# Two of three context loads moved to a second DMA queue, and five lengths of TensorE's filler work changed, in an eight-core fused two-layer cross-attention

## The chip, the cores and the metric

The kernel runs as one program on the 8 cores of one Trainium2 chip, each core on its own four of the 32 batch entries. No core talks to another. The metric is device microseconds (us) of the slowest core; the time given is the median of the runs.

## The reference, cut to what matters

```
# layer 0, one head, per batch entry: x (56 x 256), ctx (1500 x 128)
memory_proj = ctx @ W_mem.T
attn  = softmax(x @ memory_proj.T / sqrt(256))
mc    = attn @ memory_proj
gate  = sigmoid([x, mc] @ W_gate.T + b_gate)
x     = rmsnorm(x + gate * mc) * norm_w
# layer 1, 16 heads of 64
q     = layernorm(x) @ Wq / 8;   k, v = split(ctx @ Wkv)
x     = x + tanh(attn_gate) * softmax(where(mask, q @ k.T, min)) @ v @ Wo
x     = x + tanh(ff_gate) * gelu(layernorm(x) @ W1) @ W2
```

All arithmetic is fp32. The inputs that matter for the change are x and W_mem (together the first load) and the context.

## The kernel before

A core's four batch entries are worked as two halves (h = 0, 1) of two entries; the rows of a half, padded to 64 per entry, fill 128 partitions. Layer 0 multiplies x by W_mem once (`queries0`), so that the scores of a half are a product of that and the transposed context, in three ranges of 500 keys (c = 0, 1, 2). The transposed context of half 1 is loaded (`ctxT`); that of half 0 is made on the chip: `turn(c)` transposes range c of the loaded context (`ctx`) on TensorE, ScalarE and VectorE (`turned_in`, lines 381 and 588) copy one batch entry each out of PSUM, and `scores0(0, ...)` (line 879) multiplies. Layer 0 of half 0 then goes through softmax, contexts, gate and norms; layer 1 runs 28 tiles of attention in a software pipeline (`fast`), and a last stage does the output projection and the feed-forward part.

Every engine has its instructions in an order written by hand; semaphores join them. All large loads are issued on SyncE's DMA queue, in the order of first use: `pack1` (x and W_mem, 384 KB, needed by `queries0`), `mrow` (the mask, which VectorE reduces to a flag that ScalarE's queue sends back to memory at line 540), the three ranges of `ctx` of half 0 (512 KB each, needed by `turn(0)`, `turn(1)`, `turn(2)`), then `pack2`, `pack3`, `pack4`, `ctxT` and the weights.

TensorE's list holds filler matmuls that compute nothing that is used: 128 x 128 products of a constant tile `warm` (the memory of `yd`) into a PSUM bank that is overwritten later. `warm_up` (line 836) issues WARM of them at the start, `keep_busy(bank, count)` (line 841) issues `count` of them at four places. One fp32 filler stands as two matmul records in the trace, so `x20` is ten fillers. The order around the change, of TensorE:

```python
            warm_up()
            queries0()
            keep_busy(7, 10)
            turn(0)
            pe.wait_ge(v_q0, 1)
            keep_busy(6, 4)
            turn(1)
            scores0(0, (0,))
            turn(2)
```

Later, between `scores0(1)` and `queries1(0, 0)` (layer 1's queries of half 0, line 952), stands `rows1(0)` (line 939), which transposes the normalised rows `ya` that VectorE writes at line 643; ScalarE (line 409) and VectorE (line 653) turn its result into `lnT`, which `queries1` reads. Fillers stand ahead of `rows1(0)` and behind it.

Of the kernel before, what the change touches and what calls it, by code (L numbers as in the profile page):

```python
# [17 lines left out]
def xattn_kernel(nc, xt_wmem, gate_w, gate_rows_in, rows, ctxt_in, ctx_in, mask, mask_last, wq_in_d, wkt_in_d, wv_in_d, wo_in_d, w1_in_d,  # L18
# [27 lines left out]
    FIRST = [GROUPS[u][0] * QT + GROUPS[u][1][0] for u in range(len(GROUPS))]  # L46
    RING = 8
    LEAD = 4
    WARM = 7
    TB = 3  # L50
    NEG = -3.4028234663852886e38
    EPS0, EPS1 = 1e-6, 1e-5
# [1 line left out]
    with ExitStack() as stack:  # L54
        def sb(name, shape, dt=fp32):
            return stack.enter_context(nc.sbuf_tensor(name, shape, dt))
# [6 lines left out]
        def sem(name):  # L63
            return stack.enter_context(nc.semaphore(name))
# [29 lines left out]
        ctx = sb("ctx", [128, HALVES, 3, J, 4, E])  # L94
# [76 lines left out]
        ctx_arrived = [[sem(f"ctx_arrived{h}{c}") for c in range(3)] for h in range(HALVES)]  # L171
# [59 lines left out]
        @block.sync  # L231
        def _(sp):
            def load(dst, src, arrived):
                sp.dma_start(dst, src).then_inc(arrived, 16)

            def load_ctxT(c):
                load(ctxT[:, 1, c].rearrange("p j m -> p (j m)"), ctxt_in[1, c], ctxT_in[c])

            def load_ctx(h, c):
                load(ctx[:, h, c].rearrange("p j t e -> p (j t e)"), ctx_in[h, c], ctx_arrived[h][c])  # L240

            load(pack1[:, :], xt_wmem, pack1_in)
            load(mrow[:, :], mask, mrow_in)
            for c in range(3):
                load_ctx(0, c)
            load(pack2[:, :], gate_w, pack2_in)
            load(pack3[:, :], gate_rows_in, pack3_in)
            load(pack4[:, :], rows, pack4_in)
            for c in range(3):
                load_ctxT(c)  # L250
            for k in range(2):
                load(wq[:, k].rearrange("p t n -> p (t n)"), wq_in_d[k], wq_in[k])
            load(wkT[:, :, :], wkt_in_d, wk_in)
            sp.dma_start(mask_u8.rearrange("p b m -> p (b m)"),
                         bass.AP(mask_last.tensor, mask_last.offset, [[0, 128], [1, NB * CH]])).then_inc(mask_in, 16)
            for c in range(3):
                load_ctx(1, c)
            load(wv[:, :, :], wv_in_d, wv_in)
            load(wo[:, :, :], wo_in_d, wo_in)

            sp.wait_ge(pe_s0, 3 * HALVES)
            sp.wait_ge(p_cT, HALVES)
            load(w2, w2_in_d, w2_in)

            sp.wait_ge(pe_q, 2 * HALVES)
            load(w1[:, :, :], w1_in_d, w1_in)
            for h in range(HALVES):
                sp.wait_ge(v_out, h + 1)
                sp.dma_start(out[h], yd[:, h, :]).then_inc(out_st, 16)
            sp.wait_ge(out_st, 16 * HALVES)  # L270
# [93 lines left out]
        def _(act):  # L364
# [97 lines left out]
            def hidden_in(h):  # L462
                for k in range(2):
                    act.wait_ge(pe_h, 2 * h + k + 1)
                    nc.scalar.activation(
                        h1T[:, h, 4 * k:4 * k + 4, :, 0:S],
                        ps[:, W1B[h][k], 0:4 * T].rearrange("p (k j s) -> p k j s", k=4, j=J),
                        ACT.Gelu).then_inc(a_gelu, 1)
# [62 lines left out]
            def last_stage():  # L531
# [2 lines left out]
                rows2_in(1)  # L534
                hidden_in(1)

            act.wait_ge(p_const, 2)
            nc.scalar.activation(first_exp[:, :], ones[:, 0:1], ACT.Exp)
            act.wait_ge(v_flag, 1)
# [289 lines left out]
        def _(pe):  # L829
            mm, tr = nc.tensor.matmul, nc.tensor.transpose  # L830

            def warm_up():

                pe.wait_ge(v_warm, 1)
                for _ in range(WARM):
                    mm(ps[:, 7, 0:128], warm[:, :], warm[:, :], start=True, stop=True)  # L836

            def keep_busy(bank, count):

                for _ in range(count):  # L840
                    mm(ps[:, bank, 0:128], warm[:, :], warm[:, :], start=True, stop=True)  # L841

            def queries0():
                pe.wait_ge(pack1_in, 16)
                for t in range(DT):
                    ins = mm(ps[:, 6, 0:HALVES * 128], wmem[:, t, :], xT[:, t, :], start=(t == 0), stop=(t == DT - 1))
                ins.then_inc(pe_q0, 1)
# [8 lines left out]
            def turn(c):  # L856
                pe.wait_ge(p_const, 1)
                pe.wait_ge(ctx_arrived[0][c], 16)
                if c == 2:
                    pe.wait_ge(v_cT, 1)  # L860
                    pe.wait_ge(a_cTj, 1)
                for j in range(J):
                    for t in range(4):
                        ins = tr(turned(c, j)[:, t * KP:(t + 1) * KP], keys_of(j, 4 * c + t), ident[0:KP, 0:KP])
                ins.then_inc(pe_cT, 1)

            def scores0(h, chunks=(0, 1, 2)):

                pe.wait_ge(v_q0, 1)
                if h:  # L870
                    pe.wait_ge(v_wz, 2)
                for c in chunks:
                    if h:
                        pe.wait_ge(ctxT_in[c], 16)
                    else:
                        pe.wait_ge(v_cT, c + 1)
                        pe.wait_ge(a_cTj, c + 1)
                    for j in range(J):
                        ins = mm(ps[SP * j:SP * j + SP, SET[h] + c, 0:BANK0],  # L879
                                 q0T[:, h * 128 + SP * j:h * 128 + SP * j + SP],  # L880
                                 ctxT[:, h, c, j, :], start=True, stop=True)
                    ins.then_inc(pe_s0, 1)
# [59 lines left out]
            def rows1(h):  # L942
                pe.wait_ge(v_hat, h + 1)
                rows_T(HATB[h], h).then_inc(pe_hatT, 1)

            def queries1(h, k):
                pe.wait_ge(wq_in[k], 16)
                pe.wait_ge(v_lnT, h + 1)
                pe.wait_ge(a_lnT, h + 1)
                for i in range(4):  # L950
                    for t in range(DT):
                        ins = mm(ps[:, QB[h][k], i * T:(i + 1) * T], wq[:, k, t, i * 128:(i + 1) * 128],  # L952
                                 lnT[:, t, :], start=(t == 0), stop=(t == DT - 1))
                ins.then_inc(pe_q, 1)
# [204 lines left out]

            warm_up()  # L1160
            queries0()
            keep_busy(7, 10)
            turn(0)
            pe.wait_ge(v_q0, 1)
            keep_busy(6, 4)
            turn(1)
            scores0(0, (0,))
            turn(2)
# [8 lines left out]
            contexts0_T(0)  # L1177
            projections0(0)
            scores0(1)
            keep_busy(2, 8)  # L1180
            rows1(0)
            keep_busy(2, 3)
            queries1(0, 0)
            queries1(0, 1)
            absorb(0, 0)
# [82 lines left out]
```

## Time and profile before

| | before |
|---|---|
| median of 3 runs | 123.52 us (123.15 to 123.89) |
| the profiled execution, its own time | 123.13 us |
| its span on the slowest core, core 5 | 121.3 us |
| spans of the eight cores | 120.2 to 121.3 us |
| TensorE (PE) busy | 114.7 us, 95% of the span |
| VectorE (DVE) busy | 70.9 us, 58% |
| ScalarE (ACT) busy | 60.2 us, 50% |
| GpSimd (POOL) busy | 19.6 us, 16% |
| granted TensorE clock, mean of the span | 1.000 on core 5 |
| the chain of work that ended last | TensorE for 79% of the span, VectorE for 13% |

The time of the execution is 1.8 us more than the span, which runs from the first to the last instruction. PEld is TensorE's loading of weights, which lies beside its matmuls. SPq and ACTq are the DMA-issuing instructions of SyncE and ScalarE. A busy TensorE is not proof of useful work here: the fillers count as busy.

### The profile page before, as it was taken

To read this page: it belongs to the slowest core of one execution; us is meant where nothing else is said; L and a number is where in the kernel's file an instruction comes from. 1 tells how busy PE (TensorE), PEld (TensorE's weight loads), DVE (VectorE), ACT (ScalarE), POOL (GpSimd) and SP (SyncE) were. 2 spreads that over 40 slices of the span, in tenths; PEclk is the share of its full clock that TensorE was granted. 3 is DMA by queue.
4 is the path that set the end of the run, shared out by engine and by line. 5 is a ranking of instruction groups with operands and counts; after the bars stand their busy time and mean duration, and the time that the engine had idled before them with its cause. 6 is when DMAs were issued, how large, how long until landed. Compare 5 with 4: busy or idle time off the path is not lost.

```text
span 121.3 us, 2379 instructions; the slowest of 8 cores (120.2 to 121.3 us)
## 1 busy us (share of the span) xinstructions
PE 114.7 (95%) x866; PEld 100.2 (83%) x866; DVE 70.9 (58%) x209; ACT 60.2 (50%) x151; POOL 19.6 (16%) x31
## 2 busy tenths in 40 slices
PE   6999999899999999899998999999999999997991
PEld 6897479539988886799997989999999798986980
DVE  0524645265538999988679899966969610033001
ACT  4003464113593856276597787849474531901110
POOL 3000054128990150410000000000002000020000
PEclk9999999999999999999999999999999999999999
DMA  4999999999647000000081000000000000001001
GB/s 116 210 296 293 313 301 308 375 381 348 224 68 289 5 0 5 0 0 0 0 311 41 0 0 0 8 0 0 0 0 0 5 0 0 0 0 43 14 8 46
DMA packets 3344, 12.16 MB, mean 100 GB/s; under 512 B 380, under 2 KB 768, under 8 KB 2944
## 3 DMA queue, kind: packets, MB, share of 16 engines
q1 hardware_dynamic: 3320, 11.96, 30.6%
q8 instruction: 8, 0.13, 0.4%
q14 instruction: 8, 0.07, 0.2%
q10 hardware_dynamic: 8, 0.00, 0.0%
HBM read 11.70 MB, written 0.26 MB: 99 GB/s over the span
## 4 chain that ended last, share of the span: by engine, by line
PE 79%; DVE 13%; issue 4%; ACT 2%; DVEq 0%; ACTq 0%
PE ps L1043 6%; PE ps L952 6%; PE ps L1051 6%; PE ps L841 5%; PE ps L906 5%; PE ps L990 5%; PE ps L879 5%; PE ps L1027 4%; PE ps L979 4%; PE ps L1003 3%; PE ps L1019 3%; PE ps L1005 3%; PE ps L1004 3%; DVE ctxT L673 3%; PE ps L836 3%
## 5 line engine op out<-in xcount | busy, mean ns | idle before, releaser
L434 ACT ACTIVATE ctxT<-ctxT,cmin 128x375 f32<-128x375 f32 x28 | 17.1, 610 | 4.8 <-DVE cmin L673 4.3
L690 DVE TENSOR_TENSOR pT_lo<-ps,pT_hi 125x384 fp32r<-125x384 f32 x28 | 15.5, 553 | 4.9 <-ACT pT_hi L441 4.7
L673 DVE CUSTOM_DVE_ANT_0 ctxT<-ps,mbias 128x375 f32<-128x375 f32 x28 | 15.1, 541 | 1.6 <-PE ps L981 1.1
L441 ACT ACTIVATE pT_hi<-ps 125x384 fp32r<-125x384 f32 x28 | 13.6, 487 | 3.0 <-PE ps L990 3.0
L990 PE MATMUL ps<-ident,ctxT 128*125 128x128 f32 x84 | 13.7, 274 | 0.1
L684 DVE TENSOR_SCALAR ctxT<-ctxT,rsum 128x375 f32<-128x375 f32 x28 | 12.6, 450 | 1.0
L990 PEld LDWEIGHTS ps<-ident,ctxT 128*125 128x125 f32 x84 | 12.6, 186 | 0.5 <-DVE ctxT L684 0.3
L979 PE MATMUL ps<-cT_hi,q_hi 128*128 128x376 f32 x28 | 11.6, 413 | 0.6 <-DVE cmin L673 0.5
L1003 PE MATMUL ps<-pT_hi,cn_hi 125*128 125x256 f32 (+1 forms) x36 | 11.8, 328 | 0.0
L1004 PE MATMUL ps<-pT_lo,cn_hi 125*128 125x256 f32 (+1 forms) x36 | 10.8, 300 | 0.0
L1005 PE MATMUL ps<-pT_hi,cn_lo 125*128 125x256 f32 (+1 forms) x36 | 10.8, 300 | 0.0
L316 POOL TENSOR_SCALAR small<-mv 128x1 f32<-128x1 f32 x2 | 0.5, 228 | 55.5 <-DVE mv L638 55.5
L981 PE MATMUL ps<-cT_hi,q_lo 128*128 128x376 f32 x28 | 9.3, 334 | 0.0
L980 PE MATMUL ps<-cT_lo,q_hi 128*128 128x376 f32 x28 | 9.3, 334 | 0.0
L446 ACT ACTIVATE oT<-ps 128x256 f32<-128x256 f32 (+1 forms) x12 | 5.0, 420 | 8.2 <-PE ps L1005 8.2
L1043 PE MATMUL ps<-ffT,w_shared 128*128 128x112 f32 x64 | 7.8, 277 | 0.7 <-DVE ffT L653 0.7
L1043 PEld LDWEIGHTS ps<-ffT,w_shared 128*128 128x128 f32 x64 | 7.4, 192 | 1.1 <-issue 0.9
L952 PE MATMUL ps<-lnT,w_shared 128*128 128x112 f32 x64 | 7.7, 276 | 0.0
L1027 PE MATMUL ps<-wo,vT 128*128 128x256 f32 x32 | 7.6, 380 | 0.0
L841 PEld LDWEIGHTS ps<-yd 128*128 128x128 f32 x50 | 6.7, 210 | 1.0 <-issue 0.8
L952 PEld LDWEIGHTS ps<-lnT,w_shared 128*128 128x128 f32 x64 | 7.4, 192 | 0.1
L1051 PE MATMUL ps<-ctxT,vT 128*128 128x256 f32 x32 | 7.2, 380 | 0.0
(112 smaller groups left out, 215.3 us busy)
## 6 DMA issues: line engine op xcount, KB each, us to landing
ctx<-in_ctx SPq DMA_DIRECT2D x6, 512.0 KB, 13.1
ctxT<-in_ctxt SPq DMA_DIRECT2D x3, 500.0 KB, 13.1
w_shared<-in_wq SPq DMA_DIRECT2D x2, 512.0 KB, 15.8
wo<-in_wo SPq DMA_DIRECT2D x1, 1024.0 KB, 18.3
ctxT<-in_w SPq DMA_DIRECT2D x1, 1024.0 KB, 6.2
w_shared<-in_w SPq DMA_DIRECT2D x1, 1024.0 KB, 5.9
pack<-in_gate_rows SPq DMA_DIRECT2D x1, 512.0 KB, 10.6
wkT<-in_wkt SPq DMA_DIRECT2D x1, 512.0 KB, 16.8
```

The costliest lines, as they stand in the source:

```text
L434: nc.scalar.activation(v, v, ACT.Exp, bias=cmin[:, n:n + 1], scale=-1.0, accum_out=sums[:, n:n + 1]).then_inc(a_exp, 1)
L441: nc.scalar.activation(pT_hi[0:KP, u % 2, :, cols], transposed(n), ACT.Copy).then_inc(a_pT, 1)
L673: v.tensor_tensor_reduce(out=sc[:, n % RING, :], in0=ps[:, SB[n % 2], ODD:ODD + CH], in1=mbias[:, b, :], scale=-1.0, scalar=-NEG, op0=ALU. ...
L690: v.tensor_tensor(pT_lo[0:KP, u % 2, :, cols], transposed(n), pT_hi[0:KP, u % 2, :, cols].bitcast(fp32), ALU.subtract).then_inc(v_pT, 1)
L952: ins = mm(ps[:, QB[h][k], i * T:(i + 1) * T], wq[:, k, t, i * 128:(i + 1) * 128], lnT[:, t, :], start=(t == 0), stop=(t == DT - 1))
L979: mm(bank, q_hi[:, b, cols], cT_hi[:, b, :], start=True, stop=False)
L990: ins = tr(ps[0:KP, TBANK + n % TB, t * 128:(t + 1) * 128], sc[:, n % RING, t * KP:(t + 1) * KP], ident[:, :])
L1003: mm(ps[:, OB, 0:w], cn_hi[0:KP, b, t, :], hi, start=(t == 0), stop=False)
L1004: mm(ps[:, OB, 0:w], cn_hi[0:KP, b, t, :], lo, start=False, stop=False)
L1005: ins = mm(ps[:, OB, 0:w], cn_lo[0:KP, b, t, :], hi, start=False, stop=(t == KT - 1))
L1043: ins = mm(ps[:, W1B[h][k], i * T:(i + 1) * T], w1[:, t, f * 128:(f + 1) * 128], ffT[:, t, :], start=(t == 0), stop=(t == DT - 1))
L1051: ins = mm(ps[:, YB[h], 0:D], h1T[:, h, f].rearrange("p j s -> p (j s)"), w2[:, f, :], start=(f == 0), stop=(f == FT - 1))
```

## The change

The first and the third range of the context of half 0 leave SyncE's list and are issued by ScalarE on its own DMA queue, as its first two instructions. The second range stays on SyncE's queue, which goes from `mrow` to it and then to `pack2`. The filler counts go from 7 to 8 (warm-up), 10 to 4 (before `turn(0)`), 4 to 2 (before `turn(1)`), 8 to 3 (before `rows1(0)`) and 3 to 2 (behind it). Nothing else moves. In the changed kernel the lines between the two edits bear numbers lower by one, those of TensorE numbers higher by one.

```diff
-    WARM = 7
+    WARM = 8
...
-            for c in range(3):
-                load_ctx(0, c)
+            load_ctx(0, 1)
             load(pack2[:, :], gate_w, pack2_in)
...
+            for c in (0, 2):
+                act.dma_start(ctx[:, 0, c].rearrange("p j t e -> p (j t e)"), ctx_in[0, c]).then_inc(ctx_arrived[0][c], 16)
             act.wait_ge(p_const, 2)
             nc.scalar.activation(first_exp[:, :], ones[:, 0:1], ACT.Exp)
...
             queries0()
-            keep_busy(7, 10)
+            keep_busy(7, 4)
             turn(0)
             pe.wait_ge(v_q0, 1)
-            keep_busy(6, 4)
+            keep_busy(6, 2)
             turn(1)
...
             scores0(1)
-            keep_busy(2, 8)
+            keep_busy(2, 3)
             rows1(0)
-            keep_busy(2, 3)
+            keep_busy(2, 2)
             queries1(0, 0)
```

The start of TensorE's list before (line, operation, output<-inputs, size, and here xN counts program matmuls, so each filler once):

```order
L836 MATMUL ps<-yd 128x128 x7
L846 MATMUL ps<-pack 128x256 x2
L841 MATMUL ps<-yd 128x128 x10
L864 MATMUL ps<-ident,ctx 128x125 x8
L841 MATMUL ps<-yd 128x128 x4
L864 MATMUL ps<-ident,ctx 128x125 x8
L879 MATMUL ps<-ctxT,q0T 64x500 x2
L864 MATMUL ps<-ident,ctx 128x125 x8
```

The same place of TensorE's list with the change, where L837 is the warm-up, L847 `queries0`, L842 the fillers, L865 the transposes and L880 the scores:

```order
L837 MATMUL ps<-yd 128x128 x8
L847 MATMUL ps<-pack 128x256 x2
L842 MATMUL ps<-yd 128x128 x4
L865 MATMUL ps<-ident,ctx 128x125 x8
L842 MATMUL ps<-yd 128x128 x2
L865 MATMUL ps<-ident,ctx 128x125 x8
L880 MATMUL ps<-ctxT,q0T 64x500 x2
L865 MATMUL ps<-ident,ctx 128x125 x8
```

Between `warm_up` and the third transposition, seven fillers fewer stand in the list (21 before, 14 now); no other work has moved past anything.

The start of ScalarE's list with the change (before, it began with the table load, its second row here):

```order
L537 DMA ctx<-in_ctx 128x1024 x2
L539 ACT_TABLE_LOAD
L539 ACTIVATE first_exp<-ones 1x1
L541 DMA flag_row<-flags 1x4x1
L380 ACTIVATE ctxT<-ps 128x500 x3
```

The two context loads stand ahead of all of ScalarE's work, the loading of its function table and the issue of the flag's DMA among it.

## Rows read from the trace of the kernel before

**Rows 1.** Chain that ended last, in order of time: start us, us, engine and line, records.
```profile
1.05 3.36 PE ps L836 x14
4.41 1.71 PE ps L846 x4
6.11 2.76 PE ps L841 x20
8.88 0.85 PE ps L864 x8
9.73 0.90 PE ps L841 x8
10.63 0.85 PE ps L864 x8
11.48 0.99 PE ps L879 x4
12.47 1.00 PE ps L864 x8
...
15.30 1.06 PE ps L853 x4
...
26.91 1.98 PE ps L841 x16
28.90 0.22 PE ps L939 x2
29.11 0.67 PE ps L841 x6
29.78 3.76 PE ps L952 x32
```

**Rows 2.** Timeline, SyncE's queue: start us and length of the issue of each load.
```profile
0.73 0.38 SPq L234 DMA_DIRECT2D pack<-in_xt_wmem  x1
1.62 0.35 SPq L234 DMA_DIRECT2D ctx<-in_ctx  x1
2.02 0.42 SPq L234 DMA_DIRECT2D ctx<-in_ctx  x1
2.48 0.43 SPq L234 DMA_DIRECT2D ctx<-in_ctx  x1
2.95 0.49 SPq L234 DMA_DIRECT2D pack<-in_gate_w  x1
```

**Rows 3.** The same five loads, DMA issues: KB, and us from issue to landing.
```profile
pack<-in_xt_wmem SPq DMA_DIRECT2D x1, 384.0 KB, 3.1
ctx<-in_ctx SPq DMA_DIRECT2D x1, 512.0 KB, 6.2
ctx<-in_ctx SPq DMA_DIRECT2D x1, 512.0 KB, 7.8
ctx<-in_ctx SPq DMA_DIRECT2D x1, 512.0 KB, 9.1
pack<-in_gate_w SPq DMA_DIRECT2D x1, 256.0 KB, 9.9
```

**Rows 4.** Timeline of TensorE on core 2: in brackets, idle before and releaser.
```profile
4.69 1.13 PE L846 MATMUL ps<-pack 128*128 128x256 f32 x4 [0.33 <-DMA pack<-in_xt_wmem]
8.37 1.04 PE L864 MATMUL ps<-ident,ctx 125*128 125x125 f32 x8 [0.32 <-DMA ctx<-in_ctx]
```

**Rows 5.** Timeline, core 5 near 28 us: the inputs of rows1 and of queries1.
```profile
27.49 0.41 DVE L643 TENSOR_SCALAR ya<-x,mv,small 128x256 f32<-128x256 f32 x1 [1.05 <-POOL small L308]
29.15 0.45 ACT L409 ACTIVATE lnT<-ps,pack 128x112 f32<-128x112 f32 x1 [3.24 <-PE ps L939]
```

**Rows 6.** Timeline, core 5: the mask's flag and ScalarE's first evacuation.
```profile
3.75 1.70 DVE L574 TENSOR_REDUCE any_f<-mrow 4x4 f32<-4x1500 uint8 x1 [2.75 <-DMA mrow<-in_mask]
7.08 1.06 ACTq L540 DMA_DIRECT2D flag_row<-flags  x1
9.77 0.59 ACT L381 ACTIVATE ctxT<-ps 128x500 f32<-128x500 f32 x1 [7.54 <-PE ps L864]
```

## The prediction

> **What bounds it now.** I read the cores first (spans 120.2 to 121.3 us, granted clock 1.0, so no core is throttled), then the page, then the chain that ended last. The chain is TensorE for most of the span, and in the first 30 us it is hardly anything else: warm-up, `queries0`, fillers, the three transpositions and the first scores follow each other without a gap [rows 1]. The reader is to see that in this stage nothing but the length of TensorE's list, and what it waits for, sets the time: whatever leaves it before 30 us moves everything behind it. The fillers are a part of that list: 3.36 + 2.76 + 0.90 + 1.98 + 0.67 = 9.67 us.
>
> Two things could hold the list back if fillers leave it. The first is data. From issue and landing [rows 2, 3], `pack1` is there at 0.73 + 3.1 = 3.83, range 0 at 1.62 + 6.2 = 7.82, range 1 at 2.02 + 7.8 = 9.82, range 2 at 2.48 + 9.1 = 11.58. `turn(0)`, `turn(1)` and `turn(2)` start at 8.88, 10.63 and 12.47 [rows 1]: the data is there 1.06, 0.81 and 0.89 us before its use, and the fillers are what stands between. Core 2 is tighter: there TensorE has 0.33 us idle before `queries0` and 0.32 before `turn(0)`, both ended by a DMA [rows 4]. The second is the input of `rows1` and `queries1` [rows 5].
>
> **The change, part by part.** All times are core 5's, against the profiled execution's 123.13 us (0.39 below the median of the runs).
>
> Warm-up, one filler more: 3.36 / 7 = 0.48 us each at the start. It ends at 4.89 instead of 4.41, so +0.48 unless `pack1` comes later still.
>
> Fillers 10 to 4: ten took 2.76 us; the later ones run at 0.90 / 4 = 0.225 us. (The first level is half the second: 0.48 against 0.225, TensorE at 1.2 and at 2.4 GHz, though the granted clock in the page reads 1.0 in both stretches.) Four take 0.90 to 1.10, so 1.66 to 1.86 less. Fillers 4 to 2: 0.45 less. If no data is waited for, `turn(0)` starts at 4.89 + 1.71 + 0.90 to 1.10 = 7.50 to 7.70, `turn(1)` 0.85 + 0.45 later at 8.80 to 9.00, and `turn(2)` 0.85 + 0.99 later at 10.64 to 10.84 instead of 12.47: a gain of 1.63 to 1.83. That is one bound of the front.
>
> But the data would then be the limit. With landings exactly as they are now, `turn(0)` starts at 7.82, `turn(1)` at 9.82, and `turn(2)` at the later of 9.82 + 0.85 + 0.99 = 11.66 and 11.58: a gain of 12.47 - 11.66 = 0.81.
>
> The move of the loads decides what lies between. Issue: range 0 can go at 0.73 (beside `pack1`) instead of 1.62, range 2 at about 1.15, range 1 at 1.62 instead of 2.02 [rows 2]: 0.9, 1.3 and 0.4 us sooner. Landing does not follow one for one, for the ranges land 2.00 and 1.76 us apart while they are issued only 0.40 and 0.46 apart: the transfers, not the issues, are the limit. The trace of before has no two large loads on two queues side by side, so I bound it. Best: everything comes as early as TensorE wants it (gain 1.63 to 1.83). Worst for range 1: it shares with both of ScalarE's ranges and lands when the last of the three does now, 11.58; then `turn(2)` starts at 11.58 + 1.84 = 13.42, a loss of 0.95. I take a value near the present landings, since the bytes ahead of each range are nearly the same: ranges 1 and 2 land 0.1 us sooner than now, a quarter of the 0.4 by which range 1 is issued sooner. The gain of the front is then 0.9 us.
>
> Here a rule speaks against the change. The Trainium skill, "DMA: Bandwidth & Descriptors", section "Issuing engines are not separate DMA queues", says that loads issued by several engines run on the same 16 DMA engines and interleave, and that only the sequencer's issue time is saved. By it the landings are bounded by today's, and the front gives 0.81 us at most plus the 0.4 us of issue; the 2.00 and 1.76 us between landings agree with it so far. The bound of 1.63 needs landings that it would not expect.
>
> `pack1` pays if range 0 is served beside it. At the pace of the ranges (512 KB in 1.76 to 2.00 us) its 384 KB take 1.3 to 1.5 us; at half that pace they take as much again, and it lands at about 3.83 + 1.4 = 5.2 to 5.3. The bounds are 3.83 (now) and 7.82 (behind range 0, whose bytes are then all ahead of it); I take 5.3. `queries0` then starts 0.4 us after the warm-up's end, and `turn(0)` at about 7.9 to 8.1, still ahead of what `turn(1)` at 9.7 needs (9.7 - 1.30 = 8.4). So this costs nothing up to a landing of about 5.8.
>
> ScalarE: two issues of some 0.4 us each [rows 2] push its table load to about 1.6; its first evacuation stands at 9.77 after 7.54 us of idleness [rows 6], which hides it. `mrow` may land later with `pack1`: VectorE's reduction (1.70 us) and then the flag's issue on ScalarE (1.06 us, done at 8.14) shift. If `mrow` lands 2 us later, that issue ends at 10.1, where the evacuation of range 0 (0.59 us) is due at about 8.8; done at 10.7, it is needed behind `turn(1)`, at 9.7 + 0.85 = 10.55, so 0.15 would show. For `mrow` 1.4 us later with `pack1` it is hidden, and I cost it at nothing.
>
> `pack2` and what follows on SyncE's queue: `pack2` lands at 2.95 + 9.9 = 12.85, and is used at 15.30 [rows 1], at 14.4 with the gain of the front. The bytes ahead of it are the same. Nothing.
>
> Fillers 8 to 3 before `rows1`: they end at 28.89 now, and the rows they precede were written at 27.49 + 0.41 = 27.90 [rows 5]. Three take 3 x 1.98 / 8 = 0.74 and end at 27.65; `rows1` starts at 27.90 to 27.95 instead of 28.90: 0.95 to 1.00 less. What hid behind five of the fillers and ends last now is the norm's path on VectorE and GpSimd. TensorE is idle for 0.3 us there, as core 2 is ahead of `turn(0)` [rows 4], whose eight records took 1.04 us, not double. This work starts behind the front and moves with it, so the terms add. Fillers 3 to 2 behind `rows1`: it ended at 29.11, `lnT` is complete at 29.15 + 0.45 = 29.60, `queries1` starts at 29.78. With two they end at 29.56; the start becomes 29.60 to 29.65: 0.15 less. Sum of the back: 1.1 us. Behind it stand engines that wait for each other, no load.
>
> Sum: front 0.9, back 1.1, together 2.0 us. 123.13 - 2.0 = 121.1 for a profiled execution, and 123.52 - 2.0 = 121.5 for the median.
>
> **The rivals.**
> - All data early. Two queues fill each other's gaps and every range is there when TensorE comes. Front 1.63 to 1.83, sum 2.7 to 2.9: 120.6 to 120.8. For it: the loads leave up to 1.3 us sooner. Against it: landings 2.00 and 1.76 us apart show the transfers as the limit.
> - Range 1 late. It is alone on a queue shared with `pack1`, and ranges 0 and 2 on the other go by it. It lands at 11.58; front -0.95, sum 0.15: 123.4, no change that can be told. With it landing at 10.7 the front is -0.07 and the sum 1.0: 122.5. For it: two ranges and `pack1` compete for the bytes that two of them use now. Against it: it is issued 0.4 us sooner.
> - `pack1` late, slower than before. Range 0 is served first; `pack1` lands at 7.82, and TensorE, idle from 4.89, is at its lower level when it goes on: 1.71 for `queries0`, 4 x 0.48 for the fillers, twice 0.85 for `turn(0)` give `turn(1)` at about 7.82 + 1.71 + 1.92 + 1.70 + 0.96 = 14.1 and `turn(2)` at about 16: front -3.5, sum -2.4: 125.9. At the upper level behind `queries0` the same landing gives `turn(2)` at 13.57, front -1.1, sum 0. It decides from a landing of `pack1` of about 6.5 us (lower level) or 8.4 (upper). For it: core 2 already waits for `pack1` [rows 4]. Against it: both are issued at the same instant, so no more than the half of it is likely.
>
> **How the numbers follow.** Forecast (front 0.4 to 1.3): 0.47, its own range 121.1 to 122.0. All early: 0.20. Range 1 late: 0.22. `pack1` late: 0.11. A change of 0.5%, 0.6 us, is about what a measurement of this kernel can tell from none. Faster by over 0.5% (below 122.9): 0.47 + 0.20 + 0.09 of the late range 1 = 0.76. Within: the other 0.13 and 0.02 of the late `pack1` = 0.15. Slower: 0.09. The range leaves out half of the late `pack1`, a part of the late range 1 and the lower end of the early case: 120.5 to 123.3.
>
> **What would show it.** Right: `turn(2)` starts about 0.9 us sooner than 12.47, with a DMA on `ctx` as the releaser of `turn(1)`; `rows1` starts with VectorE's L644 as the releaser, and another 1.0 us sooner, `queries1` 2.0 us sooner than 29.78 and the spans 2.0 us shorter on the slowest core. `pack1` lands between 4.5 and 5.8. Wrong in the front: TensorE idle over 1 us before `turn(1)`, or before `queries0` with matmuls of 0.48 us behind it. Wrong in the back: `rows1` later than 1 us before its place relative to `scores0(1)`. What would make it wrong as a whole is a landing of `pack1` or of range 1 over 1.5 us later than I take it.

## The result, and the profile after

The changed kernel is slower: 125.74 us median of 10 runs (124.62 to 126.23) against 123.47 us (123.15 to 125.29) for the kernel before in the same measurement. The ratio is 1.0161, 95% interval [1.0119, 1.0203], which is 1.5 to 2.5 us. Ratios and intervals, here and below, are of the runs in the fast state alone and need not be the quotient of the medians. The prediction said 121.5, with 120.5 to 123.3 as its range. The profiled execution took 124.91 us, with a span of 123.1 us on the slowest core, now core 2, and the spans spread from 120.4 to 123.1 us.

The place is the first microseconds. The chain that ended last, on core 2, in order of time (start us, length, what; `...` marks lines left out), which answers to [rows 1]:

```profile
0.73 7.38 DMA pack<-in_xt_wmem
...
8.16 1.68 PE ps L847 x4
9.84 1.71 PE ps L842 x8
11.55 1.14 PE ps L865 x8
12.69 0.45 PE ps L842 x4
13.14 0.85 PE ps L865 x8
13.99 0.99 PE ps L880 x4
14.98 1.00 PE ps L865 x8
...
29.99 0.42 DVE ya L644
...
30.46 0.45 PE ps L940 x2
...
30.94 0.45 ACT lnT L408
...
31.53 1.56 PE ps L953 x12
```

The chain no longer begins with fillers but with one DMA, the load of x and W_mem. TensorE's timeline on the same core (in brackets the idle time before, and what ended it) shows what it cost (the first list), and core 3's (the second) shows how differently the neighbour fares:

```profile
1.05 3.78 PE L837 MATMUL ps<-yd 128*128 128x128 f32 x16 [1.05 <-DVE yd L790]
8.16 1.68 PE L847 MATMUL ps<-pack 128*128 128x256 f32 x4 [3.32 <-DMA pack<-in_xt_wmem]
9.63 1.91 PE L842 MATMUL ps<-yd 128*128 128x128 f32 x8
11.34 1.35 PE L865 MATMUL ps<-ident,ctx 125*128 125x125 f32 x8
```

```profile
5.99 1.13 PE L847 MATMUL ps<-pack 128*128 128x256 f32 x4 [1.53 <-DMA pack<-in_xt_wmem]
6.96 1.05 PE L842 MATMUL ps<-yd 128*128 128x128 f32 x8
7.85 1.02 PE L865 MATMUL ps<-ident,ctx 125*128 125x125 f32 x8
8.70 0.61 PE L842 MATMUL ps<-yd 128*128 128x128 f32 x4
10.21 1.05 PE L865 MATMUL ps<-ident,ctx 125*128 125x125 f32 x8 [0.90 <-DMA ctx<-in_ctx]
```

On core 2 TensorE waits 3.32 us for `pack1`, and afterwards the four fillers (x8) take 1.91 us where core 3's take 1.05. The DMA issues of core 2 (KB, us from issue to landing), which answer to [rows 3], in the order range 0, `pack1`, range 2, range 1:

```profile
ctx<-in_ctx ACTq DMA_DIRECT2D x1, 512.0 KB, 7.6
pack<-in_xt_wmem SPq DMA_DIRECT2D x1, 384.0 KB, 7.4
...
ctx<-in_ctx ACTq DMA_DIRECT2D x1, 512.0 KB, 9.2
...
ctx<-in_ctx SPq DMA_DIRECT2D x1, 512.0 KB, 10.5
```

`pack1` took 7.4 us to land, where it took 3.1 in the rows of before. Over the eight cores it took 5.1 to 7.4 us, before 3.0 to 3.9. Busy time by stretch on core 2 (PEclk, the granted clock, is the third figure from the end; the last is GB/s moved):

```profile
1.50:3.50 2.00, 2.00 (x11) 2.00 (x11) 0.00 (x0) 1.49 (x2) 0.39 (x3) 1.00 0.64 110
3.50:5.50 2.00, 1.33 (x7) 1.04 (x5) 0.00 (x0) 0.00 (x0) 0.00 (x0) 1.00 1.05 265
5.50:8.50 3.00, 0.34 (x2) 0.32 (x3) 0.98 (x1) 0.00 (x0) 0.00 (x0) 1.00 0.95 269
8.50:12.00 3.50, 3.50 (x16) 3.24 (x15) 1.55 (x6) 0.00 (x0) 0.00 (x0) 0.51 0.99 304
```

From 5.5 to 8.5 us TensorE works 0.34 us, and then the granted clock is 0.51, its level of 1.2 GHz, from 8.5 to 12 us.

That is one form of the loss. The profiled execution, 0.8 us below the median, has it on its slowest core. In 9 of the 12 executions of the changed kernel whose clocks are on record, the slowest core has a mean granted clock of 1.000 and a span of 123.4 to 124.4 us, longer than the 122.8 to 123.2 us of the other three. What a core with such a clock can do is seen on core 6 of this trace:

```profile
1.05 3.78 PE L837 MATMUL ps<-yd 128*128 128x128 f32 x16 [1.05 <-DVE yd L790]
7.43 2.08 PE L847 MATMUL ps<-pack 128*128 128x256 f32 x4 [2.60 <-DMA pack<-in_xt_wmem]
9.30 1.56 PE L842 MATMUL ps<-yd 128*128 128x128 f32 x8
10.70 1.02 PE L865 MATMUL ps<-ident,ctx 125*128 125x125 f32 x8
```

Behind the wait its `queries0` takes 2.08 us where core 3's takes 1.13, and its fillers 1.56 where core 3's take 1.05, although its granted clock reads 1.00 throughout, as it does over the slow warm-up [rows 1]. So here no fall is on record: TensorE is at its lower pace before the wait and still is behind it. A granted clock of 1.00 in these microseconds does not prove the upper level; the lengths of the matmuls show it. Two kept traces have such a core as their slowest: core 6 of the run with the queues alone (2.08 us for `queries0`) and core 5 of the run with range 2 alone (2.08, then 1.91 for the four fillers). For the nine executions themselves only spans and clocks are kept.

The account of the profiled execution, from the chains of the slowest cores of before and after: the third transposition starts at 14.98, before at 12.47, so 2.51 us later. `queries0` starts 8.16 - 4.41 = 3.75 later; between the two lie 6.82 us instead of 8.06, since fillers are gone, although TensorE is slower there. `queries1` starts at 31.53 instead of 29.78, 1.75 later, so 0.76 is won back around `rows1`. That agrees with the growth of the span (121.3 to 123.1) and of the profiled execution (123.13 to 124.91), 1.8 us each. The medians grew by 2.3 us; the rest lies in executions such as those with the longer spans above.

### The profile page after: what moved, and what is told of

Read it like the earlier page. It is cut to its first block, busy times and chain, and to the rows that moved or that the text cites. A ratio compares the mean times of both kernels' runs of the same rounds, so it can differ in the third digit from the quotient of the medians.

```text
span 123.1 us, 2327 instructions; the slowest of 8 cores (120.4 to 123.1 us)
## 1 busy us (share of the span) xinstructions
PE 112.7 (92%) x840; PEld 97.8 (79%) x840; DVE 70.7 (57%) x209; ACT 60.0 (49%) x151; POOL 19.6 (16%) x31
## 3 DMA queue, kind: packets, MB, share of 16 engines
q10 hardware_dynamic: 296, 1.05, 3.0%
## 4 chain that ended last, share of the span: by engine, by line
PE 70%; DVE 15%; DMA 6%; issue 4%; ACT 2%; POOL 1%; DVEq 0%; ACTq 0%; POOLq 0%
PE ps L1044 6%; DMA pack<-in_xt_wmem 6%; PE ps L953 6%; PE ps L1052 6%; PE ps L907 5%; PE ps L991 4%; PE ps L1028 4%; PE ps L980 4%; PE ps L1004 3%; PE ps L1020 3%; PE ps L1005 3%; PE ps L1006 3%; DVE ctxT L674 3%; PE ps L966 3%; PE ps L982 3%
## 5 line engine op out<-in xcount | busy, mean ns | idle before, releaser
L1005 PE MATMUL ps<-pT_lo,cn_hi 125*128 125x256 f32 (+1 forms) x36 | 10.8, 300 | 0.0
L1006 PE MATMUL ps<-pT_hi,cn_lo 125*128 125x256 f32 (+1 forms) x36 | 10.8, 300 | 0.0
L380 ACT ACTIVATE ctxT<-ps 128x500 f32<-128x500 f32 x3 | 1.8, 587 | 11.7 <-PE ps L865 11.7
```

Source lines behind the costliest of these rows:

```text
L1005: mm(ps[:, OB, 0:w], cn_hi[0:KP, b, t, :], lo, start=False, stop=False)
L1006: ins = mm(ps[:, OB, 0:w], cn_lo[0:KP, b, t, :], hi, start=False, stop=(t == KT - 1))
```

## The experiments

**Queue theory:** a load issued beside `pack1` on another queue takes DMA time from it, so `pack1` lands late, TensorE waits, and behind the wait it works at its lower level. **Filler theory**, the rival: the missing fillers cost TensorE its clock and with it the time. A second rival: the second queue is slow by itself, whatever its bytes.

**The fillers alone.** All counts of the change, all loads on SyncE's queue.

```diff
-    WARM = 7
+    WARM = 8
-            keep_busy(7, 10)
+            keep_busy(7, 4)
-            keep_busy(6, 4)
+            keep_busy(6, 2)
-            keep_busy(2, 8)
+            keep_busy(2, 3)
             rows1(0)
-            keep_busy(2, 3)
+            keep_busy(2, 2)
```

> All five filler counts of the change, all loads on SyncE's queue as before. Queue theory (the loads beside x and W_mem make that first load late, and this alone costs the time): the first load lands at 3.8 to 4.6 us as before, no idle time over 0.5 us before queries0, the third transposition starts about 0.6 to 0.8 us sooner than before, queries1 another 0.7 sooner, time 1.3 to 1.5 us under the kernel before. Filler theory (without the fillers TensorE falls to its lower level and this costs the time): slower than before by 1 us or more, the granted clock under 1 on several cores.

Measured: 122.19 us against 123.30, ratio 0.9919 [0.9892, 0.9946]: faster, by 0.7 to 1.3 us where 1.3 to 1.5 were expected. The granted clock is 0.999 to 1.000 on all cores, and the transpositions take 1.02 to 1.07 us on all of them, the upper level. `pack1` lands 3.1 to 3.7 us after its issue. TensorE's timeline on the slowest core, 1:

```profile
4.63 1.25 PE L846 MATMUL ps<-pack 128*128 128x256 f32 x4
5.71 1.05 PE L841 MATMUL ps<-yd 128*128 128x128 f32 x8
8.37 1.04 PE L864 MATMUL ps<-ident,ctx 125*128 125x125 f32 x8 [1.61 <-DMA ctx<-in_ctx]
...
11.98 1.04 PE L864 MATMUL ps<-ident,ctx 125*128 125x125 f32 x8 [0.22 <-issue]
```

The reader is to see that the list now waits 1.61 us for range 0, and that the transposition behind the wait is still at the upper level (1.04 us). The third transposition stands at 11.98 on this core, some 0.4 us sooner than before on core 5, less than the 0.6 to 0.8 expected. The filler theory falls: with the loads on one queue the shorter fillers cost nothing.

**The queues alone.** Ranges 0 and 2 on ScalarE's queue, all fillers as before.

```diff
-            for c in range(3):
-                load_ctx(0, c)
+            load_ctx(0, 1)
...
+            for c in (0, 2):
+                act.dma_start(ctx[:, 0, c].rearrange("p j t e -> p (j t e)"), ctx_in[0, c]).then_inc(ctx_arrived[0][c], 16)
             act.wait_ge(p_const, 2)
```

> Ranges 0 and 2 on ScalarE's queue, all filler counts as before. Queue theory: the first load lands at 5.1 to 7.4 us after its issue as in the changed kernel, TensorE is idle for 1.8 to 3.8 us before queries0, and as the ten and eight fillers come on top the time is 3 to 4 us over the kernel before, over the changed kernel too. Filler theory: with the fillers back the loss is gone, time within 0.6 us of before.

Measured: 127.80 us, ratio 1.0344 [1.0300, 1.0388], 4.2 us slower than before by it (3.7 to 4.8). `pack1` lands 5.3 to 6.8 us after its issue, and TensorE waits 1.66 to 3.15 us for it. Moving the loads is the whole loss, and more than the whole; the shorter fillers of the change give part of it back. The two effects do not simply add (4.2 - 1.0 would be 3.2 us, the change lost 2.0): the ten fillers behind the wait take 2.39 to 4.17 us here, before 2.39 to 2.97, so leaving six of them out is worth more behind a late `pack1`.

**The back alone.** Only the two counts around `rows1`.

```diff
-            keep_busy(2, 8)
+            keep_busy(2, 3)
             rows1(0)
-            keep_busy(2, 3)
+            keep_busy(2, 2)
```

> Only the fillers around rows1 are shortened, 8 to 3 and 3 to 2. The sum of the prediction says 1.1 us less; the spacing seen in the changed kernel, from the scores of half 1 to queries1, says 0.7 us less; filler theory says no gain or a loss.

Measured: 122.40 us, ratio 0.9935 [0.9913, 0.9956], so 0.5 to 1.1 us less; 0.8 by the ratio; the interval holds the 0.7, and its far end comes near the 1.1 of the prediction. TensorE on core 7:

```profile
26.67 0.94 PE L841 MATMUL ps<-yd 128*128 128x128 f32 x6
27.79 0.44 PE L939 MATMUL ps<-ident,ya 128*128 128x128 f32 x2 [0.18 <-DVE ya L643]
28.07 0.61 PE L841 MATMUL ps<-yd 128*128 128x128 f32 x4
28.86 0.89 PE L952 MATMUL ps<-lnT,w_shared 128*128 128x112 f32 x6 [0.18 <-ACT lnT L409]
```

Both waits now end last, each with 0.18 us of idleness. The reader is also to see that `rows1` takes 0.44 us from its start on an idle engine; behind a filler it added only 0.22 to the chain [rows 1], since there its first record started at 28.73 us, before the filler's end at 28.89.

**Range 2 alone beside the first load.** The changed kernel with range 0 back on SyncE's queue.

```diff
+            load_ctx(0, 0)
             load_ctx(0, 1)
...
-            for c in (0, 2):
+            for c in (2,):
```

> As the changed kernel, but range 0 is back on SyncE's queue behind the mask, so that range 2 alone is on ScalarE's queue. Queue theory, any load beside the first one makes it late: the first load lands 1.3 to 2 us later than before (one load beside it instead of two in a row), range 0 lands later than before too, time between the kernel before and the changed one. If only range 0 ahead of it did the harm: the first load at 3.8 to 4.6 us and time about 1.3 us under before.

Measured: 125.76 us, ratio 1.0201 [1.0167, 1.0236], as slow as the changed kernel (the intervals overlap), not between. `pack1` lands 4.9 to 7.6 us after its issue with 512 KB beside it, 5.1 to 7.4 with twice that. So range 0 is not special, and a second load behind the first on that queue adds nothing to the delay of `pack1`: what is served beside it at the same time does the harm.

**ScalarE issues after the first load has landed.**

```diff
+            act.wait_ge(pack1_in, 16)
             for c in (0, 2):
```

> The changed kernel, but ScalarE waits for the landing of the first load before it issues ranges 0 and 2 on its own queue. Queue theory (the harm is bytes beside the first load): the first load lands 3.0 to 3.9 us after its issue as before, TensorE has no idle time over 0.5 us before queries0; range 0, issued 3 us later and beside range 1, lands at 8.5 to 9.5, and the time is 122.5 to 123.5. If two queues are slow as such, or ScalarE's work is: the loss stays, 125 or more.

Measured: 130.19 us, ratio 1.0554 [1.0494, 1.0614], the slowest of all. `pack1` landed 3.1 to 3.9 us after its issue again, as the queue theory says, and `queries0` started without a wait; but the expected time was missed by 7 us. By its time alone this run fits the rival that two queues are slow as such; the landing of `pack1` speaks against that, and the mask on the second queue, below, tests it. Range 0, issued at 4.58 us on core 3, lands 9.8 us later:

```profile
ctx<-in_ctx ACTq DMA_DIRECT2D x1, 512.0 KB, 9.8
```

TensorE waits 6.6 to 8.4 us for it on the eight cores, and the clock falls on all (means of 0.960 to 0.973). SyncE's loads that had been issued by then are served at least in part ahead of it: on core 3 `pack4`, issued at 2.95, lands 9.0 us later, at 11.95, and range 0 only at 14.38. I had taken an even share from the moment of issue.

**A longer warm-up.** The changed kernel with 20 fillers at the start.

```diff
-    WARM = 8
+    WARM = 20
```

> The changed kernel with 20 fillers in the warm-up instead of 8, so that TensorE works until about 7.9 us, the loads as in the changed kernel. If the idle time ahead of queries0 also costs TensorE's higher level afterwards: the granted clock is 1.0 on all cores, the rows from queries0 to the second transposition stay at the upper level, and the slowest cores save 0.8 to 1.4 us against the changed kernel: 124.3 to 125.0. If only the late landing costs: 125.7 as the changed kernel, or more.

Measured: 123.72 us, ratio 1.0024 [1.0001, 1.0048] to the kernel before; the changed kernel's interval begins at 1.0119. So 12 fillers that compute nothing save 2.0 us by the medians (125.74 - 123.72) and 1.7 by the two ratios, where 0.8 to 1.4 were expected; the intervals do not exclude 1.4. `pack1` is as late as ever (6.8 us after its issue on core 4, the slowest), but the clock is 0.999 or 1.000 on all cores, and `queries0` takes 1.03 to 1.13 us on all of them, the upper level, where the changed kernel's takes 1.13 to 2.08. On core 4:

```profile
1.05 7.68 PE L837 MATMUL ps<-yd 128*128 128x128 f32 x40 [1.05 <-DVE yd L790]
8.56 1.03 PE L847 MATMUL ps<-pack 128*128 128x256 f32 x4
9.43 1.05 PE L842 MATMUL ps<-yd 128*128 128x128 f32 x8
10.32 1.02 PE L865 MATMUL ps<-ident,ctx 125*128 125x125 f32 x8
```

`queries0` starts even later than on core 2 of the changed kernel (8.56 against 8.16), yet the first transposition starts 1.02 us sooner, at 10.32 against 11.34. This separates the two parts of the loss: the wait, which stays, and the lower level behind it, which is gone when TensorE works through the wait. The latter agrees with the Trainium skill, "TensorE: Matmul & The Clock Gate", "Part 1: The HAM clock gate", which says that the array's clock is throttled unless activity releases it.

**The mask on the second queue.** The fillers of the change; the ranges on SyncE's queue, and only the 5.9 KB of the mask issued by ScalarE at the start.

```diff
-            load(mrow[:, :], mask, mrow_in)
...
+            act.dma_start(mrow[:, :], mask).then_inc(mrow_in, 16)
             act.wait_ge(p_const, 2)
```

> All filler counts of the change; the three ranges on SyncE's queue as before, only the mask (5.9 KB) is issued by ScalarE at the start. If a load beside the first one harms by its bytes: the first load lands as before, at 3.8 to 4.6 us, and the time is that of the run with the fillers alone, 122.0 to 122.4. If the second queue harms by being used at all: the first load lands at 5 us or later and the time is 124 or more.

Measured: 121.90 us, ratio 0.9883 [0.9826, 0.9940], as with the fillers alone. `pack1` lands 3.1 to 3.7 us after its issue. Using the second queue with 5.9 KB costs nothing that can be told; with 512 KB it does. Whether bytes or the number of packets decide was not separated.

**Counts chosen from the rows.** All loads as before; warm-up 7, and 4, 2, 4 and 3 fillers.

```diff
-            keep_busy(7, 10)
+            keep_busy(7, 4)
-            keep_busy(6, 4)
+            keep_busy(6, 2)
-            keep_busy(2, 8)
+            keep_busy(2, 4)
```

> All loads as before; warm-up 7, fillers 4 and 2 before the transpositions, 4 before rows1 and 3 behind it as before. The wait for the rows ended last with 3 fillers and took 0.18 us beyond the writer's end, so a fourth should cost at most 0.07 us, and the third filler behind rows1 nothing: 122.0 to 122.3, the best of these kernels or equal to it.

Measured: 121.91 us, ratio 0.9893 [0.9846, 0.9941]: faster than both kernels, and not to be told from the two runs with the ranges on one queue and the change's counts (0.9919, 0.9883).

**ScalarE issues 1 us later.** The changed kernel with both loads issued behind the table load and the first exponential.

```diff
-            for c in (0, 2):
-                act.dma_start(ctx[:, 0, c].rearrange("p j t e -> p (j t e)"), ctx_in[0, c]).then_inc(ctx_arrived[0][c], 16)
             act.wait_ge(p_const, 2)
             nc.scalar.activation(first_exp[:, :], ones[:, 0:1], ACT.Exp)
+            for c in (0, 2):
+                act.dma_start(ctx[:, 0, c].rearrange("p j t e -> p (j t e)"), ctx_in[0, c]).then_inc(ctx_arrived[0][c], 16)
```

> The changed kernel, but ScalarE issues ranges 0 and 2 behind its table load and first exponential, at about 2.3 us instead of 0.73. If the harm is what is served beside the first load, and bytes on two queues share evenly: the first load lands at 3.8 to 4.6 us, range 0 (issued 0.7 us later than before) at 8 to 9, time 122.2 to 123.2. If a load on the second queue waits behind what SyncE has handed out already, as the run that waited for the first load suggests (range 0 landed 9 us after its issue): the first load lands as before, but range 0 only at 10 to 12 us, TensorE is idle for 3 us or more before the first transposition, and the time is 125 or more.

Measured: 125.68 us, ratio 1.0127 [1.0072, 1.0182]. ScalarE issued at 1.68, sooner than I had thought, and still `pack1` landed as before, 3.1 to 3.8 us after its issue: here one microsecond of distance is enough to protect it. But the first transposition waits 1.73 to 4.04 us for range 0 and starts at 9.2 to 10.8, between what the two theories expected, so this does not tell them apart. On core 1, the slowest:

```profile
6.15 1.05 PE L842 MATMUL ps<-yd 128*128 128x128 f32 x8
10.02 1.90 PE L865 MATMUL ps<-ident,ctx 125*128 125x125 f32 x8 [2.82 <-DMA ctx<-in_ctx]
11.72 1.06 PE L842 MATMUL ps<-yd 128*128 128x128 f32 x4
12.57 1.87 PE L865 MATMUL ps<-ident,ctx 125*128 125x125 f32 x8
```

```profile
7.00:10.00 3.00, 0.21 (x2) 0.02 (x2) 0.21 (x2) 0.00 (x0) 0.00 (x0) 0.88 0.90 292
10.00:13.00 3.00, 2.98 (x15) 3.00 (x16) 0.68 (x1) 0.59 (x1) 0.00 (x0) 0.50 0.95 313
```

The same fall of the level, one load later: after 3 us with 0.21 us of work the clock is 0.50, and a transposition of 1.04 us takes 1.90. The length of the wait alone does not decide it: on cores 0 and 3 the transposition behind waits of 3.10 and 2.87 us took 1.04, the upper level, and on core 6 the one behind 2.15 us took 1.90.

**The same with range 2 alone.**

```diff
+            load_ctx(0, 0)
             load_ctx(0, 1)
...
             nc.scalar.activation(first_exp[:, :], ones[:, 0:1], ACT.Exp)
+            for c in (2,):
```

> The same with range 2 alone on ScalarE's queue, ranges 0 and 1 on SyncE's. By the first theory: the first load lands as before, range 0 a little later than before (8 to 9 us), time 122 to 123.5. By the second: ranges 0 and 1 land as before and range 2 at 10 to 13 us, idle time before the third transposition instead of the first, time 122.5 to 124.5.

Measured: 126.50 us, ratio 1.0236 [1.0157, 1.0316]; both theories expected less. `pack1` landed 3.1 to 4.1 us after its issue. Ranges 0 and 1, on SyncE's queue in their old order, became late by what was served beside them: the first transposition started at 7.8 to 10.4 us, the second at 10.9 to 13.0, with the clock under 1 on five cores.

## Why the prediction was wrong, step by step

**`pack1` pays if range 0 is served beside it: the step that failed.** The prediction put the landing at 5.3 us and the harmless limit at 5.8, and so entered the term at nothing; the landing was 5.8 to 8.1 over the cores (0.73 plus 5.1 to 7.4). On the slowest it was 8.1, beyond even the bound of 7.82, and `queries0` started 3.75 us later. The mechanism was named, as the rival "`pack1` late", and given 0.11; its sign, TensorE idle over 1 us before `queries0` with matmuls of 0.48 us behind it, is what core 2 shows. The size was off for two reasons. The pace: at half the pace of the ranges, `pack1` was to take 1.4 us more; the luckiest core took 2.0 us more than in the rows of before, the slowest 4.3. And the evenness: I worked with one core's rows, but the time is that of the slowest core, and the second queue set the cores apart. The argument "both are issued at the same instant, so no more than the half of it is likely" has no row behind it.

**The move decides what lies between: wrong.** Ranges 1 and 2 were to land 0.1 us sooner than now; on core 2 range 1 landed at 1.59 + 10.5 = 12.1 instead of 9.82, even the bound taken as worst, 11.58, was passed, and only the later start of everything hid it. On cores 1, 3 and 4, where `pack1` came sooner, the late range 1 shows: TensorE waits 0.31 to 0.96 us for it. From 1.5 to 7.5 us the mean of the eight cores moved (199 + 223 + 279) x 2 = 1.40 MB before, and (179 + 280 + 249) x 2 = 1.42 MB in the changed kernel. The bytes come no sooner; they only come in another order, and the first that is needed is then later. That agrees with what the prediction quoted from the Trainium skill, "DMA: Bandwidth & Descriptors", "Issuing engines are not separate DMA queues": loads that several engines issue run on the same DMA engines and interleave. I used it as a bound on the gain of the ranges, and not for what the interleaving takes from the load ahead of them.

**The clock was priced right in direction, and not joined to the right chance.** The rival had TensorE at its lower level behind the wait, 125.9 us; the measured 125.74 is near it, but in part by luck, for on the profiled core the path was another: `pack1` somewhat later (8.1 instead of 7.8), the level back sooner, and 2.51 us lost in the front, not 3.5. The lower level stood in that rival only. With its terms (1.71 + 1.92 + 1.70 + 0.96 + 0.85 + 0.99 = 8.13 us from the landing to `turn(2)`) a landing at the forecast's own 5.3 puts `turn(2)` at 13.4, a loss of 0.96; so "this costs nothing up to a landing of about 5.8" held for the upper level alone.

**Unhindered fillers: right that data would be the limit; the size is not borne out.** With landings unchanged the front was to give 0.81 us. With the fillers alone TensorE waits for range 0 on seven of the eight cores (0.42 to 1.81 us), so data is the limit. They gave 1.0 us in all (0.7 to 1.3), of which the back accounts for 0.8 (0.5 to 1.1) in its own run: what is left for the front by these intervals, 0.2, can't be told from nothing; the rows of the slowest core show 0.4.

**Fillers around `rows1`: right mechanism, mis-sized.** The wait for the rows and then for `lnT` ends last, as said, with L644 and ScalarE as what ended them. The sum was 1.1 us; the chains show 0.76, and the run of the back alone 0.8. `rows1` itself starts 0.95 us sooner relative to the third transposition (30.46 - 14.98 = 15.48, before 28.90 - 12.47 = 16.43), just the term; but it takes 0.45 us instead of 0.22, so 0.23 of it is lost again. From `lnT`'s start to `queries1` it is 31.53 - 30.94 = 0.59 us, before 29.78 - 29.15 = 0.63: the last filler's 0.15 was 0.04.

**What was hidden: right where it was tried.** ScalarE's two issues (0.73 to 1.62 us) pushed its table load to 1.65, and nothing waited for it. The flag's issue on ScalarE moved to 10.80 on core 2 and ended at 12.00, and ScalarE's first evacuation began at 12.72, released by TensorE and not held by the issue.

**What stays open.** Why the slow core of a pair (below) is slow, why TensorE's level falls on one core and not on another behind waits of like length, and how the DMA engines choose between the queues. The runs show that a load issued on ScalarE's queue at 4.6 us lands 9.8 us later, and one issued at 0.73 5.6 to 7.6 us later; no run separates a backlog handed out earlier from a share that is less than even.

## What to carry to other kernels

A load that everything waits for should have the DMA engines to itself: before a second queue is put beside it, price that first load as the later one of the two, on the slowest core, since here no bytes came sooner overall. Filler work was cheap next to the gap that it covered: on core 2 a gap of 3.3 us cost its own length and then some 3.5 us at TensorE's lower level, while fillers in its place cost time only where they outlast the load. Not every such gap cost the level (3.10 and 2.87 us above did not), so read the lengths of the matmuls behind it. Test such a change edit by edit: here a gain of about 1 us from the fillers was buried under a loss of about 4 us from the queues.

## What the runs showed of the hardware that was not expected

With two large loads side by side at the start, the cores split in pairs. GB/s moved from 1.5 to 3.5 us, cores 0 to 7:

| run | 0, 1 | 2, 3 | 4, 5 | 6, 7 |
|---|---|---|---|---|
| before | 226, 145 | 201, 208 | 192, 222 | 216, 178 |
| fillers alone | 196, 214 | 220, 167 | 194, 202 | 210, 196 |
| changed kernel | 120, 252 | 110, 231 | 229, 134 | 123, 232 |
| queues alone | 151, 219 | 114, 240 | 119, 230 | 134, 231 |
| range 2 alone beside | 223, 129 | 153, 246 | 240, 122 | 240, 130 |
| warm-up of 20 | 109, 242 | 125, 243 | 141, 234 | 240, 142 |

In all 16 pairs of the four runs with a large load beside `pack1`, one core moves 109 to 153 GB/s and its neighbour 219 to 252; which one differs from run to run. With one queue most pairs lie closer together (the widest, 226 and 145, does not). The Trainium skill, "Trainium Kernel Development and Optimization", "NeuronCore Architecture", counts the main memory by pairs of cores, 24 GiB for each pair, which fits the pairing; that sharing it is the cause was not shown. The stretch counts from each core's own start, and no row shows whether the two cores of a pair start together. The slowest core sets the time, so the unlucky half of each pair does: its `pack1` took 6.4 to 7.4 us in the changed kernel, and its neighbour's 5.1 to 5.9.
